# Patch sums of a vision tower: pixel pairs dealt to four column tiles, with a second matmul that adds and spreads them

### What is the reference?

```python
def _L0_tok_ref(x, channel_weights):            # x: (64, 12, 224, 224)
    K = 16; n = 224 // K
    pooled = x.reshape(Bb, Cc, n, K, n, K).sum(axis=(3, 5))
    out = jnp.einsum('bcij,ce->bije', pooled, channel_weights)
    return out.reshape(Bb, n * n, EMBED)        # (64, 196, 192)
...
h = _L0_tok_ref(x, L0_tok_channel_weights)
h = h + _L0_attn_ref(_layernorm(h), L0_attn_qkv_weight, L0_attn_proj_weight)
h = h + _L0_ffn_ref(_layernorm(h), ...)         # experts on q, k, v, then attention and a projection
```

### What does the change do?

Each of the eight pixel pairs of a row (times two channel halves) used to be one matmul into all 128 output partitions. Now pairs are dealt to four column tiles of 32 output partitions each (step 0s): tile j takes the pairs at w = 4j and 4j + 2, through the narrow `part_sel`, which places the 12 channels once. VectorE adds the two pixels of a pair (step 0r), and one matmul of 128x196 with the 0/1 matrix `spread` adds the four tiles and puts the sums at the six places (the new 0p). VectorE copies that from PSUM and splits it as before. On TensorE 0s stands behind 3q0, and 0p stays where it was; on VectorE 0r stands behind 2n and ahead of 1w. The refill of the pixel buffers waits for 0s instead of 0p.

```diff
-... 4b5 2n 3q0 3v0 4u0 4u1 3q1 2m 3v1 0p 4u2 2o          (TensorE)
+... 4b5 2n 3q0 0s 3v0 4u0 4u1 3q1 2m 3v1 0p 4u2 2o
-... 4k 2n 1w 1z 0p 3w 2o 3z                              (VectorE)
+... 4k 2n 0r 1w 1z 0p 3w 2o 3z
...
                 if name == "0q" and not (isinstance(b, int) and b + 1 >= BATCH):
-                    sp.wait_ge(pooled_raw, b)
+                    sp.wait_ge(parts_summed, b)
                     load_x(b + 1, 1 - odd)
...
+                if name == "0s":
+                    pe.wait_ge(x_loaded[odd], 96 * b + (96 if odd else 192))
+                    t_banks[1].take(pe, i, [(part_sums_ready, 1, 1, 0)])
+                    for m in range(2):
+                        for c in range(2):
+                            for j in range(4):
+                                w = 4 * j + 2 * m
+                                mm = nc.tensor.matmul(bank(T1)[32 * j:32 * j + 32, 0:2 * TOK], part_sel[:, c],
+                                                      x_rows[odd][:, c, :, w:w + 2], start=m == 0 and c == 0,
+                                                      stop=m == 1 and c == 1, skip_group_check=True)
+                    mm.then_inc(parts_summed, 1)
                 if name == "0p":
-                    pe.wait_ge(x_loaded[odd], 96 * b + (96 if odd else 192))
+                    pe.wait_ge(part_sums_ready, b + 1)
                     t_banks[1].take(pe, i, [(pooled_split, 1, 1, 0)])
-                    for c in range(2):
-                        for w in range(0, PATCH, 2):
-                            mm = nc.tensor.matmul(bank(T1)[:, 0:2 * TOK], pool_sel[:, c], x_rows[odd][:, c, :, w:w + 2],
-                                                  start=c == 0 and w == 0, stop=c == 1 and w == PATCH - 2)
-                    mm.then_inc(pooled_raw, 1)
+                    nc.tensor.matmul(bank(T1)[:, 0:TOK], spread[:], pooled_full[:], start=True, stop=True
+                                     ).then_inc(pooled_raw, 1)
...
+            for c in range(2):
+                nc.vector.tensor_copy(part_sel[:, c, CG * c:CG * c + CG], row_of[:])
             for r, _ in POOL_SLOTS:
-                for c in range(2):
-                    nc.vector.tensor_copy(pool_sel[:, c, r + CG * c:r + CG * c + CG], row_of[:])
+                for j in range(4):
+                    nc.vector.tensor_copy(spread[32 * j:32 * j + 32, r:r + CHAN],
+                                          ident[32 * j:32 * j + 32, 32 * j:32 * j + CHAN])
...
+            def sum_parts(b):
+                dve.wait_ge(parts_summed, b + 1)
+                dve.wait_ge(pooled_raw, b)
+                nc.vector.tensor_reduce(pooled_full[:], bank(T1)[:, 0:2 * TOK].rearrange("p (t w) -> p t w", w=2),
+                                        X, ALU.add).then_inc(part_sums_ready, 1)
+
             def split_pooled(b):
                 dve.wait_ge(pooled_raw, b + 1)
                 pool_steps.start(b)
                 raw = pooled_full[:]
-                pool_steps.link(dve, nc.vector.tensor_reduce(
-                    raw, bank(T1)[:, 0:2 * TOK].rearrange("p (t w) -> p t w", w=2), X, ALU.add))
+                pool_steps.link(dve, nc.vector.tensor_copy(raw, bank(T1)[:, 0:TOK]))
                 pool_steps.link(dve, nc.vector.tensor_copy(pooled[:], raw))
...
```

More of the change, by code:

```diff
@@ L57 @@
 2t0 5a0 5a1 2t1 2t2 5a2 5a3 2t3 2t4 1p0 2t5 1p1 4t0 4t1 5e0 5a4 5a5 4t2 4t3 2a0 5e1 2a1 5g 2a2 4t4 4t5 2a3
-2e0 2a4 5n 2a5 4b0 3x 4b1 2e1 4b2 3g 5m 2g 4b3 4b4 5o 3d 4b5 2n 3q0 3v0 4u0 4u1 3q1 2m 3v1 0p 4u2 2o
+2e0 2a4 5n 2a5 4b0 3x 4b1 2e1 4b2 3g 5m 2g 4b3 4b4 5o 3d 4b5 2n 3q0 0s 3v0 4u0 4u1 3q1 2m 3v1 0p 4u2 2o
 """.split(),
@@ L64 @@
     "vec": """
-2t1 2t3 2t5 4t1 1s 4t3 1f 4t5 3l 5n 4b0 4b1 4b2 3g 4b3 4b4 4b5 5o 4k 2n 1w 1z 0p 3w 2o 3z
+2t1 2t3 2t5 4t1 1s 4t3 1f 4t5 3l 5n 4b0 4b1 4b2 3g 4b3 4b4 4b5 5o 4k 2n 0r 1w 1z 0p 3w 2o 3z
 """.split(),
@@ L126, in build @@
         ident16 = sb("ident16", [128, 128], BF16)
-        pool_sel = sb("pool_sel", [ROWS, 2, 128])
+        part_sel = sb("part_sel", [ROWS, 2, 32])
+        spread = sb("spread", [128, 128])
         row_of = sb("row_of", [ROWS, CG])
@@ L228, in build @@
         x_loaded = [sem(f"x_loaded{k}") for k in range(2)]
+        parts_summed = sem("parts_summed")
+        part_sums_ready = sem("part_sums_ready")
         pooled_raw = sem("pooled_raw")
@@ L738, in steps @@
                     mm.then_inc(projected[k], 1)
+            steps("0s", -1, 0, 0)
             steps("0p", -1, 0, 0)
@@ L751, in _ @@
             fills = [0]
-            for ap in (cw_slots[:], cwT_slots[:], pool_sel[:], w_two[:], values[0][:],
+            for ap in (cw_slots[:], cwT_slots[:], part_sel[:], spread[:], w_two[:], values[0][:],
                        values[1][:], split[0][:], split[1][:], probs[1][:], max_parts[:], x2T[:], nothing[:]):
@@ L940, in norm_factors @@
                 links.end()
+            sum_parts(0)
             split_pooled(0)
@@ L947, in steps @@
                 n = int(name[2]) if len(name) > 2 else 0
+                if name == "0r":
+                    sum_parts(b)
                 if name == "0p":
```

### What did one profiled run look like?

One profiled execution on the slowest core, in us unless ns is written; L12 is line 12 of the kernel. 1 busy time (PEld: TensorE's weight loads), 2 busy tenths in 40 slices (PEclk: granted clock), 3 DMA queues, 4 the chain that ended last, 5 costly groups with the idle time before them and its releaser, 6 DMA issues.

```text
span 3277.1 us, 71546 instructions
## 1 busy us (share of the span) xinstructions
PE 2877.8 (88%) x25526; PEld 2061.8 (63%) x25526; DVE 2182.8 (67%) x5200; ACT 1551.3 (47%) x2689; POOL 703.4 (21%) x777
## 2 busy tenths in 40 slices
PE   5798898898898898898898898988988988988986
PEld 3566666666666666666666666666666666666664
DVE  5567667667667666676676676676676676676674
ACT  1345445445445455455455455454454454454453
POOL 1112212212212212212212222122122122122121
PEclk8899999999999999999999999999999999999988
DMA  6212212212212212212212222222122122122000
GB/s 138 60 35 62 61 33 61 62 33 61 62 33 61 62 33 61 62 34 61 55 40 61 52 44 61 47 49 61 42 54 61 36 60 61 33 61 62 5 5 6
DMA packets 204416, 166.17 MB, mean 51 GB/s; under 512 B 18006, under 2 KB 204366, under 8 KB 204366
## 3 DMA queue, kind: packets, MB, share of 16 engines
q1 hardware_dynamic: 204366, 165.49, 22.5%
HBM read 155.81 MB, written 9.63 MB: 50 GB/s over the span
## 4 chain that ended last, share of the span: by engine, by line
PE 53%; DVE 39%; issue 7%; ACT 1%; DVEq 1%; POOL 0%; ACTq 0%; POOLq 0%
PE psum L636 20%; PE psum L681 8%; PE psum L584 7%; DVE split L861 5%; DVE split L859 4%; PE psum L684 4%; DVE smax L1013 4%; PE psum L621 3%; PE psum L606 3%; DVE x L978 3%; DVE qk_rest L850 2%; DVE heads L867 2%; PE psum L710 2%; PE psum L719 1%; DVE nt L886 1%
## 5 line engine op out<-in xcount | busy, mean ns | idle before, releaser
L636 PE MATMUL psum<-x_rows,pool_sel 96*128 96x392 f32 x2048 | 689.2, 492 | 8.7 <-DVE w_one L829 8.7
L584 PE MATMUL psum<-ident,split 98*128 98x98 bf16 x6144 | 444.4, 237 | 270.8 <-DVE heads L867 256.0
L450 ACT ACTIVATE probs<-psum 98x784 f32<-98x784 f32 x768 | 609.5, 839 | 68.9 <-PE psum L606 64.2
L433 POOL TENSOR_TENSOR split<-qk_rest,split 98x384 bf16<-98x384 f32 x256 | 235.1, 939 | 1796.2 <-DVE split L852 1796.2
L606 PE MATMUL psum<-heads 128*98 128x196 bf16 x4608 | 577.2, 255 | 43.5 <-ACT probs L450 26.3
L584 PEld LDWEIGHTS psum<-ident,split 98*128 98x128 bf16 x6144 | 401.0, 116 | 330.8 <-DVE heads L867 269.3
L636 PEld LDWEIGHTS psum<-x_rows,pool_sel 96*128 96x128 f32 x2048 | 382.7, 188 | 285.3 <-DVE w_one L829 9.0
L606 PEld LDWEIGHTS psum<-heads 128*98 128x98 bf16 x4608 | 399.2, 125 | 226.0 <-issue 128.1
L462 ACT COPY heads<-psum 128x784 bf16<-128x784 bf16 x384 | 315.7, 822 | 362.1 <-PE psum L584 362.1
L837 DVE TENSOR_REDUCE pooled_full<-psum 128x196 f32<-128x392 f32 x64 | 36.2, 566 | 661.8 <-PE psum L636 661.8
L506 ACT COPY heads<-psum 32x784 bf16<-32x784 bf16 x192 | 148.4, 803 | 613.8 <-PE psum L710 605.4
(11 more groups left out here) (141 smaller groups left out, 3348.6 us busy)
## 6 DMA issues: line engine op xcount, KB each, us to landing
x_rows<-in_x_dram SPq DMA_DIRECT2D x768, 196.0 KB, 4.1
out_dram<-result SPq DMA_DIRECT2D x64, 147.0 KB
heads<-n_L_attn_qkv_weight_dram SPq DMA_DIRECT2D x1, 432.0 KB, 4.2
heads<-in_L_ffn_W_qkv_dram SPq DMA_DIRECT2D x1, 432.0 KB, 6.0
nat_b<-in_L_ffn_B_lora_dram SPq DMA_DIRECT2D x6, 48.0 KB, 4.3
nat_proj<-_L_attn_proj_weight_dram SPq DMA_DIRECT2D x1, 144.0 KB, 4.5
nat_proj<-in_L_ffn_W_proj_dram SPq DMA_DIRECT2D x1, 144.0 KB, 4.6
nat_a<-in_L_ffn_A_dram SPq DMA_DIRECT2D x1, 96.0 KB, 6.1
```

The costliest lines, as they stand in the source:

```text
L450: nc.scalar.activation(probs[k][0:HALF, g % 2, 2 * (p % 2):2 * (p % 2) + 2, :], src, ACT.Exp, scale=SCALE).then_inc(exped[k], 1)
L584: mm = nc.tensor.transpose(to[:, at:at + HALF], split[k][:, 1 - a, s, 2 * u + h, :], ident16[0:HALF, 0:HALF])
L636: mm = nc.tensor.matmul(bank(T1)[:, 0:2 * TOK], pool_sel[:, c], x_rows[odd][:, c, :, w:w + 2], start=c == 0 and w == 0, stop=c == 1 and w ...
```

### How fast was the old version?

| what | value |
|---|---|
| time, median of 3 (lowest to highest) | 3279.77 us (3279.18 to 3280.31) |
| the profiled execution's own time, its span | 3279.03 us, 3277.1 us |
| busy: TensorE matmul, VectorE, ScalarE, GpSimd | 88%, 67%, 47%, 21% |
| chain that ended last, by engine | TensorE 53%, VectorE 39%, issue 7% |
| chain, by line | L636 (pooling matmuls) 20%, L681 8%, L584 7%, L861 5%, L859 4% |
| mean granted TensorE clock | 0.923 of full speed |

### What was expected?

TensorE's pooling was taken to set the end where the change acts. An earlier split (6.3 us) and cheaper copy (0.3 us) gave 6.6 us an iteration, 422 us over 64, less setup: 2860 us, range 2820 to 2935 us.

### What happened to the run time?

New time over old: 0.8706, so faster.

The changed kernel takes 2855.47 us (median of 4, 2855.15 to 2856.04) against 3280.04 us before on the same chip: a ratio of 0.8706, 95% interval 0.8690 to 0.8721. That is 424.6 us less, or 6.63 us for each of the 64 images.

What follows compares the result with a forecast made beforehand.

Steps and rivals of the forecast that it cites:

- That the step is on the chain, so that its length counts fully: Pooling matmuls on TensorE: on the chain for 10.59 us an iteration, with VectorE taking up its reduce only when they end.
- The length of the tiled step: Pooling in four column tiles on TensorE: between 2.7 us with perfect overlap and 3.7 us, taken as 3.2 us.
- The attention's mean of 0.058 us: Busy time per column-tiled attention matmul of half as many columns, 357.9 / 6144; used for the tiled pooling's 3.7 us limit.
- full-width matmuls run without overlap: Pooling matmuls before the change: 689.2 / 2048 = 0.336 us each, taken to run without overlap.
- From the end of 2n, the VectorE step that frees the bank, to the split of the sums: Bank released at 1613.8 us; split starts at about 1622.6 us instead of 1628.95 us, 6.3 us earlier.
- That TensorE and VectorE come out level at the split: Before the split, TensorE ends near 1622.6 us and VectorE's own work at about 1622.4 us.
- The copy in place of the reduce: VectorE at the split: copying half the elements instead of the reduce returns some 0.3 us an iteration.
- That everything behind the split moves forward unchanged: Work after the split: TensorE and VectorE keep their position to each other, so it should move forward as a whole.
- The sum: Whole kernel: 6.6 us saved an iteration, 64 x 6.6 = 422 us, less a microsecond or two of setup.
- the setup: One-off cost, taken as a microsecond or two off the total saving.
- The way to a slower kernel: Tiles fail to overlap on strided pixels: pooling takes 10.6 us, some 0.7 us an iteration lost, 3325 us; chance slower 0.05.

### Why was the prediction right, and where its terms were off?

The forecast was 2860 us, and the kernel took 2855.47 us. The main cause of the measured outcome: the pooling matmuls stood on the chain that sets the end, and four column tiles of TensorE work on them at the same time, so that the step takes 2.85 us instead of 10.59 us in each of 64 iterations. Shown by experiment: with the same narrow matmuls in the same place but all in one column tile the step took 10.70 us and the kernel 3399.6 us; with two column tiles 5.47 us and 3041.4 us.

- **That the step is on the chain, so that its length counts fully:** right. Cutting the tiles from four to two made the step 2.62 us longer, and the kernel 185.9 us longer, 2.9 us an image.
- **The length of the tiled step:** taken as 3.2 us, between 2.7 us (perfect overlap) and 3.7 us (the rate of the attention's column-tiled matmuls). It was 2.85 us, near perfect overlap: 8 x 0.336 = 2.69 us. The attention's mean of 0.058 us was the wrong measure. A group of 16 of those matmuls took 0.80 us at the full clock, 0.050 us each, but 1.41 us in a stretch that stood almost wholly at 1.2 GHz. What lies between 0.050 us and the 0.042 us of perfect overlap at half the length (0.336 / 2 / 4) stays unexplained. The forecast also said that full-width matmuls run without overlap; they last 492 ns and come every 0.336 us, so their records overlap too, and the tiles show in the factor from 0.336 to 0.091 us. The Trainium skill, "TensorEngine Tiling (Array Packing)", section "Tiling Modes", says of tiles in its key properties that "Different tiles can execute LdWeights and Matmul in parallel"; the runs agree, with 10.70 us for the step on one tile, 5.47 us on two and 2.85 us on four.
- **From the end of 2n, the VectorE step that frees the bank, to the split of the sums:** forecast 8.8 us (1613.8 to 1622.6 us), measured 8.73 us. That it came so close is luck, as misses cancel: the step was 0.35 us shorter, but it started 0.13 us after 2n, and the TensorE work between it and the spreading matmul took 5.38 us instead of 5.21 us. That 0.17 us lies in the first full-width group behind the tiled step, 0.82 us, where the same group took 0.65 us before. The kernel before shows the same extra elsewhere: four 96x384 instructions of one projection took 1.46 us behind matmuls with 32 output columns and 1.29 us behind matmuls with 98. The same section of "TensorEngine Tiling (Array Packing)" in the Trainium skill says that changing the tiling mode drains TensorE; the longer groups fit that, though no run here isolates it.
- **That TensorE and VectorE come out level at the split:** right within half a microsecond. VectorE waited 0.46 us for the spreading matmul.
- **The copy in place of the reduce:** taken as 0.3 us without a row for it, measured 0.21 us (the whole split, 1.98 to 1.77 us).
- **That everything behind the split moves forward unchanged:** the step that missed. In two iterations in a row the stretch behind the split went from 42.45 to 41.66 us, 0.40 us an iteration, of which the copy explains 0.21. The other 0.19 us go with TensorE's clock: the granted clock of these stretches was 0.84 and 0.84 before, 0.84 and 0.92 after. The forecast had no term for that. Over a run it is worth about 64 x 0.19 = 12 us. That the clock is the cause is argued: no run was made that changes the clock alone.
- **The sum:** 6.6 us an image was forecast and 6.63 us measured on average. In the steady iterations that were read it was 6.41 + 0.40 = 6.81 us, which over 64 images would be 436 us instead of 424.6. The start saves less: the setup was taken as a microsecond or two, but the first pooling matmul starts at 44.5 us instead of 40.5 us, and the first split at 51.8 instead of 53.5 us, only 1.7 us earlier; the next images, while the pipeline fills, save less too. So the total is close partly by luck: the steady gain was larger than forecast, and the start gave some of it back.
- **The way to a slower kernel:** column tiles that do not overlap were priced at 3325 us. The run without overlap took 3399.6 us, 74 us more; its own longer spreading matmul is 12 us of that. The forecast had the split start about 1 us later than before, and it starts 16.77 - 15.14 = 1.63 us later. It also counted 0.3 us for the cheaper copy, but the two stretches behind the split took 42.49 us in that run, against 42.45 us before.

The other half of the change, the place beside the second projection, brought nothing that can be measured. With the tiled pooling and its pair sums put back to where the pooling stood, the kernel took 2853.8 us, with overlapping intervals. In the new place TensorE idles 0.84 us ahead of the pooling, because the bank is still being read, and the group behind it takes 0.17 us longer: 1.01 us. In the old one it idles 0.78 us for the pair sums, and its spreading matmul takes 0.23 us longer: 1.01 us. The two cancel.

### What carries over to other kernels?

Where a matmul uses few distinct output columns and several of them add up, dealing the terms to column tiles and adding the tiles afterwards can pay: here the matmuls became 3.7 times as fast (10.59 to 2.85 us), and 3.3 times with the further 0.35 us matmul for the addition. The gain in time is the full difference only while the step is on the chain; here VectorE's own work ended 0.46 us before the new end, so any further cut of TensorE's other work between the pooling and the split could give at most that before VectorE has to be shortened too. A new place in the order has to be priced with the wait it adds (for a bank, for a partner engine) beside the wait it hides.

### What did the runs show of the hardware?

- Column tiles overlap almost fully on f32 data read as pairs with a stride of 16 elements: 32 instructions of 392 columns took 10.70, 5.47 and 2.85 us on one, two and four tiles.
- A small matmul can be longer on the chain than its size says: the 128x196 spreading matmul took 0.35 us on 128 rows behind full-width work, 0.58 us after a wait for VectorE, and 0.54 us on 32 or 64 rows.
- TensorE's clock takes part in what a saving is worth. In each iteration TensorE idles about 4 us behind the split (3.85 to 4.15 us), waiting for a copy by VectorE, and the granted clock falls from 2.4 to 1.2 GHz in that wait or just behind it. In the kernel before it stood at 1.2 GHz from 1635.4 to 1642.2 us and from 1686.6 to 1693.4 us, 6.8 us each time; in the changed kernel from 1631.5 to 1638.3 us, but in the next iteration, where the wait ended at 1675.76 us, only from 1675.9 to 1679.3 us.
- The mean granted clock of a stretch does not settle how long it takes. In the kernel before the low clock began 6.4 us behind the split in the first of these iterations and 8.4 us in the second, and the stretches took 21.03 and 21.42 us, both at a mean of 0.84. The one-tile kernel had the long low stretch each time, and its stretches behind the split took 0.42 us an iteration more than the changed kernel's; how much of that is the clock, no run isolates.
